# Router weights and row numbers of a block on VectorE, and the first block's products ahead of the last tables and the square roots

**Profiler page.** One profiled execution on the slowest core, in us unless ns is written; L12 is line 12 of the kernel. 1 busy time (PEld: TensorE's weight loads), 2 busy tenths in 40 slices (PEclk: granted clock), 3 DMA queues, 4 the chain that ended last, 5 costly groups with the idle time before them and its releaser, 6 DMA issues.

```text
span 315.7 us, 6730 instructions
## 1 busy us (share of the span) xinstructions
PE 231.2 (73%) x1632; PEld 200.9 (64%) x1633; DVE 235.7 (75%) x796; ACT 202.5 (64%) x513; POOL 220.0 (70%) x316
## 2 busy tenths in 40 slices
PE   0574683861829899998989989898889898997400
PEld 0452443440318898987888979787789787886400
DVE  4499988987556986888888778787778676775481
ACT  4727575588594678867777568667566677685300
POOL 8427877877777847777677767776767677767750
PEclk9999587867887999999999979999999999998755
DMA  5934744125875886987768687887966968859996
GB/s 140 274 119 135 209 139 135 34 93 161 249 262 176 297 287 251 348 292 267 269 222 321 206 258 267 225 311 275 246 235 248 272 238 266 272 199 221 304 267 155
DMA packets 63353, 72.16 MB, mean 229 GB/s; under 512 B 12330, under 2 KB 51277, under 8 KB 63328
## 3 DMA queue, kind: packets, MB, share of 16 engines
q1 hardware_dynamic: 49616, 59.13, 56.7%
q0 software_dynamic: 8768, 10.63, 13.2%
q10 hardware_dynamic: 4944, 2.12, 2.5%
HBM read 18.96 MB, written 12.75 MB: 100 GB/s over the span
## 4 chain that ended last, share of the span: by engine, by line
POOL 38%; issue 23%; DMA 3%; POOLq 1%; PE 1%; DVE 1%; ACT 1%
POOL expert_rows L571 17%; POOL pairs L556 4%; POOL flag L552 4%; POOL slot_rows L536 4%; POOL both L554 3%; POOL idx L560 3%; POOL mult L580 3%; DMA mult<-L_attn_x 3%; POOLq L571 1%; DVE mult L1006 0%; POOLq L147 0%; PE bank L1236 0%; PE bank L1191 0%; PE bank L1193 0%; ACT rows L685 0%
## 5 line engine op out<-in xcount | busy, mean ns | idle before, releaser
L571 POOL DMA_INDIRECT expert_rows<-rows,idx x78 | 82.1, 1052 | 46.9 <-POOL idx L560 23.6
L536 POOL DMA_INDIRECT slot_rows<-rows,posu x64 | 71.8, 1121 | 25.2 <-issue 18.9
L1016 DVE SCALAR_TENSOR_TENSOR rows<-bank,bst,rows 128x256 f32<-128x256 f32 x78 | 34.1, 478 | 32.2 <-ACT rows L685 32.1
L1191 PE MATMUL bank<-xh,w 128*128 128x256 f32 x156 | 48.1, 308 | 11.3 <-DVE xl L1033 10.1
L1191 PE MATMUL bank<-zh,wgs 128*128 128x256 f32 x156 | 48.0, 308 | 1.2 <-DVE zl L1036 1.2
L1236 PE MATMUL bank<-w3t,sh 128*128 x156 | 42.4, 338 | 6.2 <-issue 4.0
L1192 PE MATMUL bank<-zh,wgs 128*128 128x256 f32 x156 | 44.6, 286 | 0.0
L1193 PE MATMUL bank<-xl,w 128*128 128x256 f32 x156 | 44.6, 286 | 0.0
L1193 PE MATMUL bank<-zl,wgs 128*128 128x256 f32 x156 | 44.5, 286 | 0.0
L1192 PE MATMUL bank<-xh,w 128*128 128x256 f32 x156 | 44.5, 285 | 0.0
L1191 PEld LDWEIGHTS bank<-xh,w 128*128 128x128 f32 x156 | 30.2, 194 | 16.9 <-DVE rows L1016 7.4
(11 more groups left out here) (179 smaller groups left out, 619.0 us busy)
## 6 DMA issues: line engine op xcount, KB each, us to landing
w<-wt SPq DMA_DIRECT2D x39, 512.0 KB
wgs<-wt SPq DMA_DIRECT2D x39, 512.0 KB, 3.4
rows<-slot_rows SPq DMA_DIRECT2D x39, 132.0 KB, 2.8
mult<-L_ffn_w SPq DMA_DIRECT2D x24, 128.0 KB, 3.1
rows<-L_attn_x SPq DMA_DIRECT2D x8, 256.0 KB, 5.8
mult<-L_ffn_wg SPq DMA_DIRECT2D x8, 256.0 KB, 3.5
mult<-L_attn_x POOLq DMA_DIRECT2D x8, 256.0 KB, 6.0
gx<-expert_rows SPq DMA_DIRECT2D x8, 256.0 KB, 5.1
```

Source lines behind the costliest of these rows:

```text
L536: g.indirect_dma_start(out=slots_dram, in_=rows[:, c, :], in_offset=None, out_offset=bass.IndirectOffsetOnAxis(ap=posu[:, c, k:k + 1], axi ...
L571: g.indirect_dma_start(out=ys_dram, in_=y[:, at.slot(0, RING), h, :], in_offset=None, out_offset=bass.IndirectOffsetOnAxis(ap=idx[:, at.sl ...
L1016: last = v.scalar_tensor_tensor(z[:, f, :], p_x2[:, f * BLK:(f + 1) * BLK], bst[:, at.slot(0, RING), KF + f:KF + f + 1], x1s[:, f, :], ALU ...
L1191: t.matmul(dst, w_hi, hi, start=start, stop=False)
```

**Old kernel.**

| what | us |
|---|---|
| median of 3 runs (lowest, highest) | 317.79 (317.65, 318.87) |
| the profiled execution, and its span | 317.58, 315.7 |
| busy: PE, DVE, ACT, POOL | 231.2, 235.7, 202.5, 220.0 |
| chain that ended last: POOL, issue | 38%, 23% of the span |
| dispatch scatters on that chain, first result scatter | until 112.19, from 116.12 |
| first products of two blocks in a row, PE | 205.86 and 210.41 |

**Task.**

```python
xn = layernorm(x)
# recurrent layer
gate_x, gate_a = sigmoid(block_diag(xn, ig_w) + ig_b), sigmoid(block_diag(xn, ag_w) + ag_b)
log_a = -8 * gate_a * softplus(a_param)
a, a2 = exp(log_a), exp(2 * log_a)
normed = xn * gate_x * sqrt(clip(1 - a2, 1e-7))
p_prefix = clip(shifted cumprod(a, axis=time), 1e-7)
h = p_prefix * cumsum(normed / p_prefix, axis=time)
# mixture of experts: 8 experts, each token goes to 2
topv, topi = top_k(xn @ gate_w + gate_b, 2); probs = softmax(topv)
for e in range(8):
    z = (xn @ w1[e] + b1[e]) * (xn @ w2[e] + b2[e])
    y = silu(z @ wg[e] + bg[e]) @ w3[e] + b3[e]
    ffn += sum(probs * (topi == e)) * y
out = x + h + ffn
```

**Patch.** The lead and row numbers of every block go to VectorE, as they already were for the first seven, and `weigh` with its semaphore `s_lead` goes. TensorE runs the transposes and first products of block 0 ahead of the last table's product, and the 20 warm-up products go. VectorE makes the low part of block 0 ahead of the last update of the tables, and ScalarE runs block 0's step ahead of the square roots, with the exponentials and squares of the batches in another order. The loads of block 0 and of its neighbours are issued earlier.

```diff
             if at.has(k - 4):
                 sp.wait_ge(s_xl, at.plus(k - 3))
-                if not at.static or at.plus(k - 4) >= FIRST:
-                    sp.wait_ge(s_lead, at.plus(k - 3))
...
+            for j in range(2):
+                bring_rows(At(0, j), 0)
             sp.wait_ge(s_wl, E)
             sp.wait_ge(s_ball, 1)
             bring_first(At(0, 0), 0)
-            for j in range(2):
-                bring_rows(At(0, j), 0)
+            bring(At(0, 0))
...
-            def weigh(k):
...
             for j in range(NBLK):
-                if FIRST <= j + 4 < NBLK:
-                    weigh(j + 4)
                 pool.wait_ge(s_y, j + 1)
...
+                if g == 4:
+                    powers(0)
                 if g + 2 < CHUNKS:
                     normalise(g + 2)
                     to_xnT(g + 2)
-                if g >= 4:
-                    powers(g - 4)
+                if g == 5:
+                    powers(1)
+                if g == 6:
+                    squares(0)
+            powers(2)
...
-                    if at.static and at.plus(0) < FIRST:
-                        eng.wait_ge(s_xl, at.plus(1))
-                    else:
-                        eng.wait_ge(s_lead, at.plus(1))
+                    eng.wait_ge(s_xl, at.plus(1))
                     a.activation(wtanh[:, at.slot(0, RING), :], ...)
...
             step(At(-1, BODY - 1))
+            squares(1)
+            powers(3)
+            squares(2)
+            squares(3)
+            step(At(0, 0))
             for b in range(BATCH):
...
                 a.activation(mult[:, part], mult[:, part], ACT.Sqrt, scale=-0.25).then_inc(s_mult, 1)
...
-                    if at.static and at.plus(1) < FIRST:
-                        if at.has(-3):
-                            eng.wait_ge(s_y, at.plus(-2))
+                    if at.has(-3):
+                        eng.wait_ge(s_y, at.plus(-2))
+                    if at.has(1):
                         routed = xg[:, s, :, P:ROW]
                         v.scalar_tensor_tensor(chosen[:], ...)
...
             step(At(-1, BODY - 1))
-            for q in range(4):
-                clips(0, q)
+            enqueue(len(UPDATES) - 1)
+            below(0)
+            below(1)
+            table(len(UPDATES) - 1)
+            below(2)
+            below(3)
             for j in range(FIRST):
                 step(At(j // BODY, j % BODY))
+                if j == 0:
+                    for q in range(4):
+                        clips(0, q)
...
-            spread(len(UPDATES) - 1)
...
-            for n in range(WARM):
-                t.matmul(p_s2[:], ident[:].bitcast(BF16)[:, 0:P], sel[:, 0:4 * P], start=True, stop=True)
...
+            step(At(-1, BODY - 1))
+            step(At(0, 0))
+            spread(len(UPDATES) - 1)
+            pe.wait_ge(s_gate, 2 * GQ)
+            pe.wait_ge(s_table, 4 * len(UPDATES))
             load(0)
             cols = loaded(FIRST - 2)
-            for j in range(-1, FIRST):
+            for j in range(1, FIRST):
```

More of the change, by code:

```diff
@@ L64 @@
 PADT = TIME + 1
-WARM = 20
 LN_EPS, CLIP = 1e-5, 1e-7
@@ L450, in _ @@
             sp.reg_load(experts[1:], eoff[0:1, 0:BODY])
-            steps(sp, bring, range(0, FIRST), range(LOOPED, NBLK))
+            steps(sp, bring, range(1, FIRST), range(LOOPED, NBLK))
             for i in range(RING):
@@ L631, in powers, with squares @@
                 a.activation(decay[:, part], decay[:, part], ACT.Exp, scale=sp8[:, 1:2], bias=sp8[:, 1:2]).then_inc(s_dec, 1)
+            def squares(b):
+                part = slice(place(b * TIME), place(b * TIME) + TIME)
+                eng.wait_ge(s_wl, E - 1 if b == 0 else E)
+                eng.wait_ge(s_dec, b + 1)
+                a.activation(mult[:, b * TIME:(b + 1) * TIME], decay[:, part], ACT.Square).then_inc(s_a2, 1)
             eng.wait_ge(s_one, 1)
@@ L727, in _ @@
             a.activation(spt[:, 0:1], one[:], ACT.Silu)
-            steps(eng, step, range(0, FIRST), range(LOOPED, NBLK + 2))
+            steps(eng, step, range(1, FIRST), range(LOOPED, NBLK + 2))
             orr = out.rearrange("b (c p) h -> p (b c) h", p=P)
@@ L947, in _ @@
                     softplus()
-                if g + 1 in UPDATES:
+                if g + 1 in UPDATES[:-1]:
                     enqueue(UPDATES.index(g + 1))
@@ L953, in _, with below @@
                     gated((3, 4, 6).index(g))
-            table(len(UPDATES) - 1)
-            for b in range(BATCH):
+            def below(b):
                 part = slice(b * TIME, (b + 1) * TIME)
@@ L1023, in step @@
                     s = at.slot(1, RING)
-                    if at.static and at.plus(1) < FIRST:
-                        if at.has(-3):
-                            eng.wait_ge(s_y, at.plus(-2))
+                    if at.has(-3):
+                        eng.wait_ge(s_y, at.plus(-2))
+                    if at.has(1):
                         routed = xg[:, s, :, P:ROW]
-                        v.scalar_tensor_tensor(chosen[:], routed[:, :, 3:4].broadcast_to((P, HALVES, 2)), of[:, at.plus(1):at.plus(1) + 1],
+                        v.scalar_tensor_tensor(chosen[:], routed[:, :, 3:4].broadcast_to((P, HALVES, 2)), of[:, at.plus(1):at.plus(1) + 1] if at.static else of[:, bass.ds(at.plus(1), 1)],
                                                routed[:, :, 0:2], ALU.is_equal, ALU.mult).then_inc(s_chosen, 1)
@@ L1162, in _ @@
                     pe.wait_ge(s_ball, 1)
+                if g in (4, 5):
+                    turn(g + 2)
                 for q in PRODUCTS[g]:
                     gates(q)
-                if g + 2 < CHUNKS:
+                if g < 4:
                     turn(g + 2)
-            spread(len(UPDATES) - 1)
+            pe.wait_ge(s_logits, CHUNKS)
             pe.wait_ge(s_const, 1)
-            pe.wait_ge(s_gate, 2 * GQ)
-            for n in range(WARM):
-                t.matmul(p_s2[:], ident[:].bitcast(BF16)[:, 0:P], sel[:, 0:4 * P], start=True, stop=True)
-            pe.wait_ge(s_table, 4 * len(UPDATES))
             pe.wait_ge(s_bparts, 32)
```

**After the run.** The changed kernel took 298.53 us as the median of its 4 runs (294.65 to 301.02), against 318.33 us for the kernel before in the same rounds. The profiled execution took 297.21 us, with a span of 295.3 us against 315.7.

A forecast was written before the change was run, and what follows sets the result against it. The prediction took GpSimd to bound the looped part at 5.26 us a block. From 317.8 us it subtracted 11 us for the loop and 3 us for the start, giving 304 us, range 298 to 311.

The forecast's parts named there:

- ScalarE's wait ahead of its Tanh: Looped part: ScalarE idle 29.4 us in 100 until GpSimd has signalled the lead, with GpSimd bounding the kernel.
- a step after the change at 4.9 us: Looped part: time of one block with the lead on VectorE, taken as 4.9 us for what does not overlap.
- the gain in the loop at 11 us: Looped part: 0.36 us less in each of about 31 blocks, 11 us together.
- the 4.12 us for which VectorE was occupied: Looped part before the change: VectorE occupied 78 of 100 us, 4.12 us a block.
- 0.40 for the lead: Added VectorE time per block: the lead delays the low part of x by 0.40 us, read in the peeled blocks.
- 0.30 for the wait for the high part of z: Looped part: VectorE's wait for the high part of z, 0.30 us a block if it stays, making 4.82.
- 0.08 for the rest: Looped part: allowance for what does not overlap, between the summed 4.82 us and the 4.9 us taken.
- The step before, put at 5.26 us: Looped part before the change: 38 scatters in 100 us, two per block, so 5.26 us a block.
- The 4.55 us: Looped part: TensorE's own order of a block was said to take 4.55 us.
- the new start 3 us: Start: block 0 moved ahead of the roots; only about 3 us of some 7 last, because of the dispatch.
- some 7 us forward: Start: moving the first block ahead of four roots and two table loads brings the next block some 7 us forward.
- The strongest way to the other side: Loop: VectorE binds, TensorE is held up 0.40 us in each of 31 blocks, start gains nothing: about 330 us; slower 0.07.

**Why the prediction was right in its direction and its main cause, and wrong in the sizes.**

The forecast was 304 us, from 298 to 311; 0.928 of 317.8 us are 294.9.

The main cause, outright: from block 7 on GpSimd was the engine with the most work in a block. Two result scatters and the four small operations of the lead (a block's router weights and target rows) took it 5.28 us from the first scatter of one block to that of the next, without a wait for another engine, and all others went at that pace. With the lead on VectorE a step fell from 5.205 to 4.637 us, 17.6 us over the 31 steps from block 7 to 38, of 20.4 us between the profiled spans. With the lead moved alone the kernel took 300.35 us, with the new start alone (the first block's products and bias additions ahead of the last tables and the square roots) 316.75, against 318.16 before in those rounds; with both it took 298.53. And with both, but with the same four operations put back on GpSimd on data that nobody needs, it took 315.41 us: the load of the engine brings the time back by itself, also where nobody waits for its answer.

Point by point:

- The prediction said that GpSimd bounds the looped part and that ScalarE's wait ahead of its Tanh shows it. Right: that wait fell from 29.4 us in 100 to nothing. The trace of before shows it in one more way: every fourth block GpSimd also starts an addition of x (1.46 us), and there the step took 5.86 to 6.09 us instead of 4.6 to 5.4 from block 17 on.
- It put a step after the change at 4.9 us and the gain in the loop at 11 us. This is the step that failed: it came to 4.64 us and 17.6 us. Three terms were mis-sized. The sum took the 4.12 us for which VectorE was occupied, 0.40 for the lead, 0.30 for the wait for the high part of z and 0.08 for the rest. Over blocks 7 to 31 VectorE was busy 4.17 us a step before and 4.43 after, so the lead added 0.26, not 0.40. The waits that were left came to 0.28, not 0.38, 0.20 of them for the high part of z; that makes 4.70 us. And the last seven steps were priced like the others, though no next batch is prepared beside them: 4.41 us each. The step before, put at 5.26 us by the scatters that passed in 100 us, was 5.205 over these 31, so with it the 4.9 would have given 9.5 us.

The busy time by engine in these stretches, first of the kernel before from block 7 to 31, then of the changed kernel from block 7 to 31 and 31 to 38, shows this, and what binds now (us and counts of PE, PEld, DVE, ACT, POOL; granted clock; DMA share; GB/s):

```profile
126.09:251.69 125.60, 112.43 (x901) 105.58 (x899) 100.04 (x252) 88.49 (x265) 91.01 (x148) 0.99 0.80 266
...
124.60:237.50 112.90, 107.38 (x897) 102.52 (x896) 106.21 (x325) 91.35 (x266) 59.30 (x53) 1.00 0.88 292
237.50:268.36 30.86, 30.30 (x256) 29.15 (x255) 26.84 (x84) 25.84 (x76) 16.31 (x16) 1.00 0.90 288
```

In the changed kernel TensorE and VectorE are busy 95% and 94% of the first stretch, and in the second TensorE is busy 30.30 of 30.86 us: there it binds, 4.41 us a block at the full granted clock of 1.00. The 4.55 us that the prediction read from two blocks in a row as TensorE's own time for a block was a little high.

- It gave the new start 3 us, and the start was worth 1.5 at block 7 in the trace, and a ratio of 0.996 by itself. That moving the first block ahead of the roots brings the next some 7 us forward was right: block 1 began 7.4 us earlier, at 90.71 us against 98.08. That the start's gain is eaten by the dispatch was right too, by another door than the one it named. It said that no result buffer comes free before the first result scatter. What held was earlier: ScalarE may not write the first block's results until the dispatch scatters of chunks 5 and 6 have landed, since the results lie over the rows that those scatters read. The timeline of ScalarE in the changed kernel has the wait:

```profile
102.32 0.63 ACT L691 ACTIVATE rows<-bank,wsel 128x128 f32<-128x128 f32 x2 [2.69 <-DMA slot_rows<-rows,posu]
```

The kernel before wrote the same results from 105.48 us on, so 3.2 us were left there, of 10.9. How much this wait takes differs from run to run. The two runs with the same start and with four or two operations added on GpSimd, which begin only at 122 us, have it too (four, then two):

```profile
100.99 0.63 ACT L713 ACTIVATE rows<-bank,wsel 128x128 f32<-128x128 f32 x2 [0.69 <-DMA slot_rows<-rows,posu]
104.26 0.62 ACT L707 ACTIVATE rows<-bank,wsel 128x128 f32<-128x128 f32 x2 [6.88 <-DMA slot_rows<-rows,posu]
```

There block 7 began at 121.54 and at 126.18 us, against 126.09 in the kernel before: the same start was worth 4.6 us in the one execution and nothing in the other. So 1.5 us is one value of several, and the 3 us lie among them.

- It held the warm-up products to cost nothing on the path, and the lower clock to last a few microseconds. After the wait above, a lower clock took some 2 us of what was left. Busy time by engine and granted clock of TensorE, the changed kernel and, last, the kernel before:

```profile
101.00:106.00 5.00, 2.87 (x20) 2.67 (x19) 3.02 (x9) 2.97 (x9) 3.78 (x5) 0.87 0.95 325
106.00:111.00 5.00, 4.30 (x21) 4.14 (x21) 3.15 (x11) 2.62 (x8) 3.24 (x4) 0.50 0.18 62
...
106.00:111.00 5.00, 4.55 (x40) 4.44 (x40) 4.80 (x16) 3.69 (x12) 4.01 (x4) 1.00 0.86 293
```

TensorE was busy 2.87 of the 5 us to 106, and in the next 5 the granted clock was 0.50, the level of 1.2 GHz: 21 products where the kernel before, at 1.00 in the same 5 us, made 40. The steps from block 3 to 5 took 5.26 and 5.03 us against 3.98 and 4.28. The missing warm-up products alone do not bring this about: in the run above whose wait was 0.69 us, they are missing too, TensorE was busy 3.34 of the 5 us to 106, the granted clock stayed at 1.00 to 111, and the same steps took 4.02 and 4.30 us. Whether the warm-up products at their old place would have kept the clock up behind a longer wait was not tried, nor was a place for the results apart from the rows.

- The 1.3 us behind block 38 were not in the sum. GpSimd was behind there too: in the kernel before it made six scatters back to back from 287.59 to 295.19 us, and now it stands idle for 1.30 to 2.39 us ahead of each of the pairs at 268.95, 273.02 and 276.59 us.

- The strongest way to the other side, TensorE held up by the whole lead in each step, did not come: its products waited 3.2 us for the low part of x in 100 us, and 1.1 before. By its order, the products of TensorE that stand ahead of it cover most of the lead.

The page "Perfetto Trace Analysis" of the Trainium skill, under "Optimizing GPSIMD Operations", says: "Prefer implementations on other engines where possible." The traces agree for this lead of a few numbers per partition: 2.86 us on GpSimd with the restart of the scatter, 0.38 on VectorE. Under "GPSIMD Engine Instruction" the same page advises timing GpSimd by the spacing from start to start, not by the reported durations. Here the shown durations of `flag` run from 0.31 to 1.80 us over the runs, and it was the spacing of 5.28 us between two blocks' scatters that matched the step. Under "Identifying the Most-Contended Engine" it takes the share of busy time as the measure by which the binding engine is found, GpSimd's too. Here the measurement decides otherwise: before the change GpSimd was busy 70% of the span, less than VectorE with 75%, and the change that gave VectorE more to do, to 83%, made the kernel faster.

**What to carry to other kernels.**

Before work is taken from a busy engine to one that looks idle, add up from start to start what that other engine does in one turn of the loop, waits for itself included: it was 5.28 us here, while its busy share was 70%. An engine that nobody seems to wait for in every step still sets the pace through its buffers once these are full: four operations on GpSimd whose results nobody reads brought the time back from 298.53 to 315.41 us. And work brought forward at the start pays only up to the next wait that doesn't move: here 10.9 us shrank to 1.5, and in two other runs with the same start to 4.6 and to nothing.

**What was not expected of the hardware.**

- In the kernel before, a result scatter that follows another begins 0.30 us after it; one that follows the small operations begins 0.87 to 1.03 us after the last of them. So the lead with the restart took GpSimd 1.6 times the sum of its durations: 1.76 us of operations in the 2.86 us.
- With the four operations on GpSimd for nobody, the kernel ran at 4.75 us a step for 13 blocks, and only then slowed to 5.39, with single steps of over 7 us; ScalarE's first long wait for a result buffer, 3.36 us, ended at 188.55 us.
- VectorE's busy time rose by 0.26 us a step where the lead occupies it for 0.38 to 0.40; what became shorter beside it was not looked into.
